# Splitting two early loads in halves, starting products on high halves, and dividing the last block's scaling between two engines

**Profile.** One profiled execution on the slowest core, in us unless ns is written; L12 is line 12 of the kernel. 1 busy time (PEld: TensorE's weight loads), 2 busy tenths in 40 slices (PEclk: granted clock), 3 DMA queues, 4 the chain that ended last, 5 costly groups with the idle time before them and its releaser, 6 DMA issues.

```text
span 122.7 us, 2421 instructions; the slowest of 8 cores (121.5 to 122.7 us)
## 1 busy us (share of the span) xinstructions
PE 114.7 (93%) x730; PEld 101.8 (83%) x730; DVE 88.4 (72%) x129; ACT 64.1 (52%) x96; POOL 7.5 (6%) x20
## 2 busy tenths in 40 slices
PE   6987999999999999999998999999999999999920
PEld 2566999999899899888896898899989898998820
DVE  1425677579999999979769999999920673346661
ACT  4437748649788898197250739486310252322040
POOL 4000005300000000000401000000000000000020
PEclk9999999999999999999999999999999999999998
DMA  2988969999999976997985289995000000000012
GB/s 44 232 239 307 353 192 352 346 331 345 313 323 345 318 215 160 322 336 177 251 281 166 24 290 268 244 341 216 0 0 0 0 5 0 0 0 0 0 63 108
DMA packets 7915, 23.02 MB, mean 188 GB/s; under 512 B 1120, under 2 KB 1120, under 8 KB 7904
## 3 DMA queue, kind: packets, MB, share of 16 engines
q1 hardware_dynamic: 7904, 22.88, 59.7%
HBM read 22.35 MB, written 0.52 MB: 186 GB/s over the span
## 4 chain that ended last, share of the span: by engine, by line
PE 84%; DMA 5%; DVE 3%; issue 2%; ACT 1%; SPq 1%; POOLq 0%; DVEq 0%; ACTq 0%
PE sides L755 39%; PE acc L855 28%; PE sides L781 9%; DMA stage<-in_first 5%; PE sides L855 2%; PE short L838 1%; PE sides L759 1%; PE short L801 1%; SPq L398 1%; PE short L831 1%; PE sides L790 1%; DVE res L657 1%; DVE stats L665 1%; DVE W L555 1%; ACT xs L461 1%
## 5 line engine op out<-in xcount | busy, mean ns | idle before, releaser
L755 PE MATMUL sides<-xs,W 128*128 128x256 f32 x396 | 50.2, 283 | 0.2 <-DVE W L555 0.2
L755 PEld LDWEIGHTS sides<-xs,W 128*128 128x128 f32 x396 | 49.1, 191 | 1.0 <-issue 0.4
L555 DVE TENSOR_TENSOR W<-stage,W 128x1024 fp32r<-128x1024 f32 (+1 forms) x39 | 42.2, 1111 | 7.3 <-ACT W L464 6.6
L464 ACT ACTIVATE W<-stage 128x1024 fp32r<-128x1024 f32 (+1 forms) x39 | 36.8, 965 | 16.0 <-DVE stage L638 8.5
L855 PE MATMUL acc<-W,hs 128*128 128x512 f32 x111 | 26.8, 391 | 0.0
L855 PEld LDWEIGHTS acc<-W,hs 128*128 128x128 f32 x111 | 20.5, 188 | 4.0
L590 DVE TENSOR_TENSOR h<-sides,h 128x512 f32<-128x512 f32 (+1 forms) x11 | 7.3, 661 | 8.5 <-PE sides L759 8.4
L781 PE MATMUL sides<-W,xs 128*128 128x512 f32 x48 | 11.8, 394 | 0.4 <-DVE xs L610 0.4
L498 ACT ACTIVATE hs<-h 128x512 fp32r<-128x512 f32 (+1 forms) x9 | 5.4, 602 | 11.8 <-DVE h L590 11.6
L781 PEld LDWEIGHTS sides<-W,xs 128*128 128x128 f32 x48 | 8.8, 188 | 2.6 <-issue 0.8
L855 PE MATMUL acc<-W,ts 128*128 128x512 f32 x39 | 9.2, 389 | 0.0
(11 more groups left out here) (78 smaller groups left out, 84.4 us busy)
## 6 DMA issues: line engine op xcount, KB each, us to landing
stage<-in_stream SPq DMA_DIRECT2D x31, 512.0 KB, 7.7
stage<-in_stream SPq DMA_DIRECT2D x8, 256.0 KB, 6.7
stage<-in_stream SPq DMA_DIRECT2D x4, 352.0 KB, 4.7
stage<-in_first SPq DMA_DIRECT2D x4, 256.0 KB, 4.1
stage<-in_stream SPq DMA_DIRECT2D x2, 480.0 KB, 5.4
res<-in_x_rows SPq DMA_DIRECT2D x1, 512.0 KB, 7.8
out<-res SPq DMA_DIRECT2D x2, 256.0 KB, 2.0
lp<-in_local_point SPq DMA_DIRECT2D x1, 0.5 KB, 8.5
```

What stands on the lines that cost most here:

```text
L464: nc.scalar.activation(split_at(load, HI), staged_at(n), ACT.Copy).then_inc(split_hi, 1)
L555: nc.vector.tensor_tensor(split_at(load, LO), staged_at(n), split_at(load, HI).bitcast(f32), ALU.subtract).then_inc(split_done, 1)
L755: mm = nc.tensor.matmul(dst, weights, xs[:, b, k, 0:CT], start=(k == 0 and (a, b) == FIRST_PASS), stop=(layer == 1 and k == KC - 1 and (a, ...
```

**Starting point.**

| | before |
|---|---|
| time, median of 3 runs | 126.72 us (125.98 to 127.15) |
| time of the profiled execution | 124.47 us |
| its span, slowest core (all cores) | 122.7 us (121.5 to 122.7) |
| TensorE busy | 114.7 us, 93% |
| VectorE busy | 88.4 us, 72% |
| ScalarE busy | 64.1 us, 52% |
| granted TensorE clock, by core | 0.986 to 0.996 of full speed |
| TensorE's share of the chain that ended last | 84% |
| DMA's share of that chain | 5% |

**Computes.**

```python
def L0_attn(x):                       # 512 -> 512, F = 1248
    approx_up = x @ up_w.T            # S = 128
    delta = x @ gate_w.T - local_point
    out = approx_up @ local_approx_output.T
    for m in 1..6:
        d = exp(log|delta| * m - discount[m-1]) * (sign(delta) if m odd else 1)
        t = d * approx_up * (|delta| <= 2.5 if m > 4 else 1)
        out += t @ fuse_weight[:, :, m-1].T
    return out + (silu(x @ ffn_gate_w.T) * (x @ ffn_up_w.T)) @ ffn_down_w.T

def L0_ffn(x):                        # F = 1376, rank 16 on each of the three
    gate, up = lora(x, gate_w, gate_a, gate_b), lora(x, up_w, up_a, up_b)
    return lora(silu(gate) * up, down_w, down_a, down_b)

x = layernorm(x + L0_attn(x))
x = layernorm(x + L0_ffn(x))
```

**Patch.**

- Loads 8 and 9 are each fetched as two column halves, with a semaphore each, and split half by half.
- A gate or up chunk of a pair starts with its passes on the high weights (high by high, high by low) after waiting for the high half alone; the pass on the low weights follows for all four k, after the wait for the low half.
- The filler products are 7 ahead of the third expansion step instead of 3 and 2 ahead of the third and 3 and 2 ahead of the fourth.
- The two small loads (local point and discount) are issued behind load 14 instead of load 11, and some entries of ScalarE's and VectorE's orders are moved.
- Of the last row block, VectorE normalises columns 0 to 255 and SyncE stores them. VectorE subtracts the mean of columns 256 to 511 beforehand, ScalarE scales them and stores them on its own queue.

```diff
--- before.py
+++ after.py
@@ -42,7 +42,7 @@
 assert NARROW_AT + 2 * R == P and SPLITS * 2 * R == P
 WARMUPS = 9
 RES_AFTER = 24
-FILLERS = ((0, 0), (0, 0), (3, 2), (3, 2))
+FILLERS = (0, 0, 7, 0)
 DOWN_COLS = H + N2 * P
 MERGE_ROWS = slice(0, SPLITS * R)
 
@@ -101,7 +101,8 @@
 COLS = [cols_of(load) for load in LOADS]
 PLACE = PAIR * H
 STAGE = 8
-SMALL_AFTER = 11
+HALVED = (8, 9)
+SMALL_AFTER = 14
 RING = 28
 assert max(COLS) <= PLACE and FIRST == H
 
@@ -178,22 +179,22 @@
 assert [tuple(d[1:]) for d in PE_ORDER if d[0] == "down"] == [d for d in DOWNS if d not in END_DOWNS]
 ACT_ORDER = [
     ("high", 0), ("high", 1), ("high", 2), ("high", 3), ("high", 4), ("high", 5), ("high", 6), ("high", 7),
-    ("high", 8), ("silu", 0), ("high", 9), ("high", 10), ("high", 11),
-    ("h_high", 0), ("silu", 1), ("high", 12), ("high", 13), ("term_high", 0), ("high", 14), ("h_high", 1),
+    ("high", 8), ("silu", 0), ("high", 9), ("high", 10), ("h_high", 0),
+    ("high", 11), ("silu", 1), ("high", 12), ("high", 13), ("high", 14), ("h_high", 1), ("term_high", 0),
     ("high", 15), ("high", 16), ("silu", 2), ("high", 17), ("term_high", 1), ("high", 18), ("h_high", 2),
     ("high", 19), ("term_high", 2), ("high", 20), ("term_high", 3), ("high", 21), ("silu", 3), ("term_high", 4), ("high", 22),
     ("high", 23), ("high", 24), ("term_high", 5), ("h_high", 3), ("high", 25), ("high", 26), ("high", 27),
     ("silu", 4), ("term_high", 6), ("high", 28), ("high", 29), ("h_high", 4), ("high", 30), ("high", 31),
-    ("high", 32), ("high", 33), ("high", 34), ("high", 35), ("high", 36), ("x1_high", 0, 0), ("x1_high", 0, 1),
+    ("high", 32), ("high", 33), ("high", 34), ("high", 35), ("x1_high", 0, 0), ("x1_high", 0, 1), ("high", 36),
     ("high", 37), ("high", 38), ("x1_high", 1, 0), ("x1_high", 1, 1), ("high", 39), ("narrow_high",), ("high", 40),
     ("high", 41), ("silu", 5), ("high", 42), ("silu", 6), ("high", 43), ("high", 44), ("h_high", 5), ("silu", 7),
     ("h_high", 6), ("h_high", 7), ("silu", 8), ("h_high", 8), ("high", 45), ("high", 46), ("silu", 9),
-    ("silu", 10), ("high", 47), ("h_high", 9), ("high", 48), ("h_high", 10), ("normalise_first",)
+    ("silu", 10), ("high", 47), ("h_high", 9), ("high", 48), ("h_high", 10), ("normalise_first",), ("scale_last",)
 ]
 DVE_ORDER = [
     ("low", 0), ("low", 1), ("low", 2), ("low", 3), ("low", 4), ("low", 5), ("low", 6),
-    ("low", 7), ("low", 8), ("low", 9), ("product", 0), ("low", 10), ("low", 11), ("h_low", 0),
-    ("low", 12), ("product", 1), ("expansion",), ("low", 13), ("low", 14), ("h_low", 1), ("term_low", 0), ("term", 1),
+    ("low", 7), ("low", 8), ("low", 9), ("product", 0), ("low", 10), ("h_low", 0), ("low", 11),
+    ("low", 12), ("product", 1), ("low", 13), ("low", 14), ("h_low", 1), ("expansion",), ("term_low", 0), ("term", 1),
     ("low", 15), ("low", 16), ("product", 2), ("low", 17), ("term_low", 1), ("term", 2), ("h_low", 2),
     ("term_low", 2), ("term", 3),
     ("low", 18), ("term_low", 3), ("term", 4), ("low", 19), ("term_low", 4), ("term", 5), ("product", 3),
@@ -208,7 +209,7 @@
     ("h_low", 6), ("h_low", 7), ("product", 8), ("merge", 3), ("h_low", 8), ("low", 45), ("low", 46), ("merge", 4),
     ("low", 47), ("product", 9), ("merge", 5), ("h_low", 9), ("product", 10), ("low", 48), ("h_low", 10),
     ("add", 2, 0), ("sums", 2, 0), ("add", 2, 1), ("mean_variance", 2, 0), ("add_end", 2, 0), ("sums_end", 2, 0),
-    ("add_end", 2, 1), ("sums_end", 2, 1), ("mean_variance", 2, 1), ("normalise", 2, 1)
+    ("add_end", 2, 1), ("sums_end", 2, 1), ("mean_variance", 2, 1), ("shift_last",), ("normalise_last",)
 ]
 
 
@@ -395,7 +400,11 @@
                     sp.wait_ge(split_done, n - STAGE + 1)
                 src = first[n] if n < KC else stream[stream_at[n - KC]:stream_at[n - KC + 1]]\
                     .rearrange("(p c) -> p c", p=P)
-                sp.dma_start(staged_at(n), src).then_inc(staged[n % STAGE], 16)
+                if n in HALVED:
+                    sp.dma_start(staged_at(n)[:, 0:H], src[:, 0:H]).then_inc(half_staged[HALVED.index(n)], 16)
+                    sp.dma_start(staged_at(n)[:, H:PLACE], src[:, H:PLACE]).then_inc(staged[n % STAGE], 16)
+                else:
+                    sp.dma_start(staged_at(n), src).then_inc(staged[n % STAGE], 16)
                 if n == SMALL_AFTER:
                     sp.dma_start(lp[:, :], local_point.rearrange("(s a) -> s a", a=1)).then_inc(lp_loaded, 16)
                     sp.dma_start(disc[:, :], discount.rearrange("(a g) -> a g", a=1).to_broadcast([P, G]))\
@@ -405,8 +414,8 @@
             sp.wait_ge(scaled, 1)
             sp.dma_start(out_t[0], res[:, 0, :]).then_inc(stored, 16)
             sp.wait_ge(normed, MS + 1)
-            sp.dma_start(out_t[LAST_M], res[:, LAST_M, :]).then_inc(stored, 16)
-            sp.wait_ge(stored, 16 * MS)
+            sp.dma_start(out_t[LAST_M][:, 0:HC], res[:, LAST_M, 0:HC]).then_inc(stored, 16)
+            sp.wait_ge(stored, 16 * (MS + 1))
 
         @block.gpsimd
         def _(pool):
@@ -442,6 +451,14 @@
         def _(act):
             def high(n):
                 load = LOADS[n]
+                if n in HALVED:
+                    act.wait_ge(half_staged[HALVED.index(n)], 16)
+                    nc.scalar.activation(split_at(load, HI)[:, 0:H], staged_at(n)[:, 0:H], ACT.Copy)\
+                      .then_inc(half_hi, 1)
+                    act.wait_ge(staged[n % STAGE], 16 * (n // STAGE + 1))
+                    nc.scalar.activation(split_at(load, HI)[:, H:PLACE], staged_at(n)[:, H:PLACE], ACT.Copy)\
+                      .then_inc(split_hi, 1)
+                    return
                 if n in MERGES:
 
                     act.wait_ge(merge_done, MERGES.index(n) + 1)
@@ -526,8 +543,17 @@
                 act.wait_ge(rstd_made, MS + 1)
                 nc.scalar.activation(rows, rows, ACT.Copy, scale=rstd[:, 0:1]).then_inc(scaled, 1)
 
+            def scale_last():
+
+                cols = res[:, LAST_M, HC:H]
+                act.wait_ge(last_shifted, 1)
+                act.wait_ge(rstd_made, 2 * MS)
+                nc.scalar.activation(cols, cols, ACT.Copy, scale=rstd[:, LAST_M:MS]).then_inc(scaled, 1)
+                act.wait_ge(scaled, 2)
+                act.dma_start(out_t[LAST_M][:, HC:H], cols).then_inc(stored, 16)
+
             parts = {"high": high, "term_high": term_high, "silu": silu, "h_high": h_high,
-                     "x1_high": x1_high, "narrow_high": narrow_high, "normalise_first": normalise_first}
+                     "x1_high": x1_high, "narrow_high": narrow_high, "normalise_first": normalise_first, "scale_last": scale_last}
             for part, *what in ACT_ORDER:
                 parts[part](*what)
 
@@ -542,6 +568,14 @@
                                                 split_at(load, HI)[:, cols].bitcast(f32), ALU.subtract)\
                           .then_inc(made, 1)
                     return
+                if n in HALVED:
+                    halves = ((slice(0, H), half_hi, HALVED.index(n) + 1, half_lo), (slice(H, PLACE), split_hi, n + 1, split_done))
+                    for cols, high, count, made in halves:
+                        dve.wait_ge(high, count)
+                        nc.vector.tensor_tensor(split_at(load, LO)[:, cols], staged_at(n)[:, cols],
+                                                split_at(load, HI)[:, cols].bitcast(f32), ALU.subtract)\
+                          .then_inc(made, 1)
+                    return
                 dve.wait_ge(split_hi, n + 1)
                 if load[0][0] in ("lora_up", "lora_down"):
 
@@ -681,6 +715,20 @@
                 nc.vector.tensor_scalar(res[:, m, :], res[:, m, :], meanvar[:, m, 0:1], rstd[:, m:m + 1],
                                         ALU.subtract, ALU.mult).then_inc(normed, 1)
 
+            def shift_last():
+
+                cols = res[:, LAST_M, HC:H]
+                dve.wait_ge(mv_made, 2 * MS)
+                nc.vector.tensor_scalar(cols, cols, meanvar[:, LAST_M, 0:1], None, ALU.subtract)\
+                  .then_inc(last_shifted, 1)
+
+            def normalise_last():
+
+                cols = res[:, LAST_M, 0:HC]
+                dve.wait_ge(rstd_made, 2 * MS)
+                nc.vector.tensor_scalar(cols, cols, meanvar[:, LAST_M, 0:1], rstd[:, LAST_M:MS],
+                                        ALU.subtract, ALU.mult).then_inc(normed, 1)
+
             dve.wait_ge(ident_made, 1)
             for low_rows, size in ((low_narrow, R), (low_wide, 2 * R)):
 
@@ -690,7 +738,8 @@
             parts = {"low": low, "expansion": expansion, "term": next_term, "term_low": term_low,
                      "product": product, "h_low": h_low, "x1_low": x1_low, "narrow_low": narrow_low,
                      "last_rank": last_rank, "merge": merge, "add": add, "sums": sums, "add_end": add_end,
-                     "sums_end": sums_end, "mean_variance": mean_variance, "normalise": normalise}
```

(40 more changed lines are left out.)

**Estimate beforehand.** TensorE was taken to bound the kernel almost everywhere; start, load 8 and tail terms summed to 0.6 us on core 0 and about 1.0 us on core 4, 0.8 us on the slowest, giving 125.9 us (124.8 to 127.0).

**After the run.** The kernel now needs 0.83% more time.

The change made the kernel slower. In 20 runs each the changed kernel took 126.81 us in the median (125.65 to 127.92) and the kernel before 125.95 us; the ratio is 1.0083, with a 95% interval of 1.0058 to 1.0108. The forecast was 125.9 us.

The account below looks back on a forecast made before the run.

Parts of the forecast that it names:

- 0.6 to 1.0 us of gain at the two ends: Start or stalls, plus tail: gains sum to 0.6 us on core 0, about 1.0 us on core 4; slowest core 0.8 us.
- the middle unchanged: Core 0, 11.28 to 116.36 us: TensorE's products follow each other, so only stretches before, stalls inside or the tail can shorten.
- the later loads come no later: SyncE's queue: two more issues (0.4 to 0.6 us each), but small loads (0.66 and 0.62 us) move behind load 14.
- the strongest way to slower: Expansion: small loads land late, VectorE stops, splits slip, second queue's first store slow; 127.6 us; slower by over 1%: 0.07.
- the term of the end: Tail, last row block: ScalarE's half is the later and saves 0.13 us, its store 0.1 us: 0.2 us together.
- its store of half the bytes may land 0.1 us sooner: Tail: ScalarE's store of its half of the last row block may land 0.1 us sooner.
- ScalarE's 256 columns: Tail: 512 columns took 0.72 us on ScalarE, so 256 should take about 0.42 us.
- 0.4 us was said for core 0: Start of core 0: 0.24 us wait for VectorE's low half and 0.15 us of fillers go, about 0.4 us.
- the wait of 0.69 us for load 8: Core 4 at 17.44 us: the wait for load 8's low half goes nearly whole, 0.6 us.

**Why the prediction was wrong.**

The prediction put 0.6 to 1.0 us of gain at the two ends, called the middle unchanged, and gave 125.9 us; measured were 126.81 us against 125.95 us before. Two costs were missed, and both grow with eight cores, since the slowest one counts.

**Main cause: the small loads behind load 14 hold up the weights behind them.** The weights arrive as 49 loads in a fixed order on SyncE's queue, and the change issues the two small loads (local point and discount) behind load 14 instead of load 11. The prediction said of this that "the later loads come no later", and that is the step that failed. It counted the issue time on SyncE's queue (0.66 and 0.62 us) and not what happens on the DMA engines. Load 15, the first behind the small loads, landed at 28.0 to 32.7 us on the eight cores of the changed kernel's profile instead of 24.9 to 26.7 us, 3.9 to 6.8 us behind load 14 instead of 1.4 to 1.9 us.

Every run agrees on this. In each of the five other profiles with the small loads behind load 14, load 15 came 4.7 to 8.0 us behind load 14 on the latest core, also with loads 8 and 9 fetched whole (5.3 and 5.6 us) and with nothing else changed (4.7 us). In every profile with the small loads behind load 11 it came at most 2.0 us behind on any core. Moved alone in the kernel before, on a chip with a lower clock, the small loads gave 1.0048 (1.0009 to 1.0088) of its time; there VectorE stood 1.0 to 1.4 us on four cores for the local point or the ratios. Put back alone in the changed kernel at full clock, they took the longest stretch between the first pair product and the last statistics from 110.8 us to 107.9 us (107.7 us before) and the ratio from 1.0015 (0.9972 to 1.0057) to 0.9984 (0.9934 to 1.0034). The intervals of these two overlap, so the place of the small loads is shown as the cause of the late weights and of the long stretches, and its share of the time is not measured.

On the slowest core of the changed kernel the low part of load 15 began at 33.93 us instead of 29.42 us, the product of the third pair came 5.07 us later than before, and TensorE, which had no wait in this stretch before, waited 3.4 us for low halves of hidden values and 0.7 us at the turn of the layers. The chain that ended last ran 25% of its span through loads of weights.

The discount landed late by the same move, at 26.1 to 31.4 us instead of 18.3 to 19.9 us: 1.57 MB more stood in front of it, an estimated 4.7 to 5.4 us at the 293 to 335 GB/s that core 0 moved between 16 and 32 us before. VectorE, which meets the first ratio made from it at about 29 us, stood 2.32 us for it on the slowest core. The prediction named this course as the strongest way to slower, with 127.6 us and a chance of 0.07: small loads land after VectorE reaches the expansion, it stops for the ratios, and every later split slips. The landing and the slipping came true, but at full clock the stop for the ratios was not what made the splits slip. On all six cores that stood over 0.2 us for the ratios in the three profiles of the changed kernel, ScalarE had the high part of load 15 ready no more than 0.1 us before VectorE could have used it, and on four of them VectorE waited another 0.65 to 1.37 us for it. In a profile with the small loads back, one core with weights that came late and ratios in time had the same waits, 1.1 us and 0.8 us.

**Second cause: the last store waits behind an instruction packet.** The step that failed is the term of the end, "its store of half the bytes may land 0.1 us sooner". With the new end alone, the stretch from the last aggregate on was 3.86 to 3.96 us, 0.1 us less than the 3.97 to 4.15 us before, half of the 0.2 us foretold, in the main since ScalarE's 256 columns took 0.51 us and not 0.42 us. But in every profile with loads 8 and 9 halved it was 4.12 to 5.64 us. One 8 KB packet of the instruction queue, 0.3 to 2.0 us long, then sits on one of the 16 DMA engines in front of that engine's share of the last store on ScalarE's queue. With loads 8 and 9 whole again it starts after the store, and the stretch is 3.94 to 4.12 us at full clock. Halving two loads adds two DMA issues to SyncE's program and some instructions to VectorE's and ScalarE's; twelve instructions more in ScalarE's program did not move the packet, so SyncE's or VectorE's is the likely one, and neither was tried. Against the 4.02 us with whole loads the cost is 0.3 to 0.5 us in the mean over the cores of the changed kernel's profiles, and up to 1.6 us on a core of the kernel with the twelve instructions more and the small loads back. That the packet delays the store is read from their order in the traces; no run moved the packet alone.

**What was right.** The start of the block of products is earlier in most profiles, by 0.1 to 0.7 us in the mean over the cores, though it swings with the landing of the first loads; 0.4 us was said for core 0, which went from 11.28 to 10.20 us, but core 5 of the same execution waited 1.62 us for the high half of its first weights and started at 11.47 us. On core 4 the wait of 0.69 us for load 8 is gone, as said. That core 0 of the changed kernel ends at 121.7 us and not at 122.7 us shows no gain yet, as the cores of before end at 121.5 to 122.7 us. The gain shows where the loads are whole and all else is as changed: the spans, as means over the cores and over the executions that the ratios use, are 121.75 us (three executions) against 122.23 us before at full clock, and 125.97 us against 126.63 us on the chip with the lower clock, 0.5 and 0.7 us less. The changed kernel at full clock on the same chip had 122.18 us, so the halved loads cost about 0.4 us on the mean core, near the price of the late store. A gain near the forecast one is there on the mean core, and it is eaten by the two costs, the first of which falls on the slowest one.

**What stays open.** The share of each cause in the 0.86 us is not settled, as runs of the parts have intervals of 0.3 to 1%. With loads 8 and 9 whole and the small loads late, the ratio was 0.9976 (0.9944 to 1.0009) on the chip with the lower clock and 1.0112 (1.0006 to 1.0217) at full clock, from three executions; these two hardly agree. The halved loads seem to add to the delay, since load 15 landed at 29.2 us at the latest with whole loads and at 31.9 to 32.7 us with halved ones. The wait at the turn of the layers, which no core had before, stands on four or five cores in each profile with halved loads and late small loads, on two and four cores with halved loads and the small loads back, and on one with whole loads, so part of it does not come from the small loads. Why two small loads hold up the stream so much behind load 14, and why far more on two cores than on the other six, is not known: behind load 11 the next load came 1.3 to 3.9 us later, and the same with no small load there. The new order on high halves, the fillers and the moved entries were not tried alone.

**What to carry to other kernels.**

Before a small load is moved in a queue, look at what comes behind it as well as at the load itself: here the next load of weights came up to 6.8 us behind its forerunner instead of 1.9 us. For the small load itself, count the bytes that then stand in front of it, not its issue time, and compare its landing and the work behind it with the moment at which an in-order engine first needs it. When an engine stands still for a late value, look at what it needs next: without the 2.32 us that VectorE stood for the ratios, it would have stood almost as long for load 15. On several cores look at the core with the latest landing, not at the mean. After any change of the number of instructions, look at the last store for a packet of the instruction queue, since it can cost more than what the change of the end has won.

**What the runs showed of the hardware.**

- One 8 KB packet of the instruction queue holds one DMA engine for 0.3 to 2.0 us, and a store on all sixteen engines whose packets come behind it lands late (2.0 to 2.2 us without it, 2.3 to 3.8 us with it). The Trainium skill, "Runtime: NRT & Kernel Launch", section "Instruction fetch mechanics", says that instructions are fetched in blocks of 16 KiB by a DMA queue of the sequencer's own, at a cost that is mostly hidden. The trace shows packets of 8 KB, and at the end of the kernel the cost is not hidden: up to 1.6 us of the span.
- The discount, 3 KB in 128 pieces, landed 7.8 to 9.6 us after its issue before. Behind three large loads more it took 12.4 us on core 0, and 17.1 and 18.1 us on the two slowest cores of the same execution.
- A load is late when a few of the sixteen DMA engines are. Of load 15's sixteen parts, one for each engine, twelve had landed by 24.9 us on the slowest core of the changed kernel, three landed at 29.9 to 30.3 us, and the last at 32.7 us. In the kernel before the twelfth and the last on that core were 1.5 us apart.
